# Sigmoid-of-sines attention layer: TensorE's side work cut into single matmuls, half a quad's PV moved, image writes spread

## What was changed

The angle sets stay at three sets of two banks. The other work of TensorE between them is now cut finer: one head of one piece per set (`attend` takes a list of heads), one matmul of the four that make the values, and the key and query projections in two halves of the columns each. The first quad's piece t waits for sigmoid G + t of the half row; the second quad's first two pieces (EARLY) are issued right after its last sigmoid, ahead of the next half row's fourth angle set; the other two go, one head at a time, behind sets 3 to 10. The image of row 0 is written in parts in steps 10 to 14 of the first stage, with row 0's first two pair loads in steps 13 and 14, and the sync engine's first-stage loop is unrolled. The second normalisation of the first stage moves from ScalarE to VectorE, with a wait of TensorE's transposes for the copy that frees their bank.

```diff
+                    if copied and not (isinstance(row, int) and row < 2):
+                        pe.wait_ge(copied, row - 1)
...
-            def attend(b, q, t):
+            def attend(b, q, t, heads=range(G)):
                 bank = (BK_B, BK_A)[q % QPH]
-                if t == 0:
-                    pe.wait_ge(b_sig, b * UNITS_ROW + G * (q + 1))
-                for g in range(G):
+                for g in heads:
...
-            PIECES = tuple(set_of(m * BLOCKS) for m in (2, 4, 5, 7))
-            VALUES_AT, KEYS_AT, QUERIES_AT = (set_of(m * BLOCKS) for m in (19, 27, 32))
+            EARLY = 2
+            PIECES_FROM = SETS
+            PIECES = [(t, g) for t in range(EARLY, TC) for g in range(G)]
+            VALUES_FROM, KEYS_FROM, QUERIES_FROM = (set_of(m * BLOCKS) for m in (18, 27, 32))
...
-                        if s in PIECES and not (first and half == 0):
-                            attend(pb, pq, PIECES.index(s))
+                        if PIECES_FROM <= s < PIECES_FROM + len(PIECES) and not (first and half == 0):
+                            t, g = PIECES[s - PIECES_FROM]
+                            attend(pb, pq, t, (g,))
...
+                            values(BK_A, nh, s - VALUES_FROM)
...
                     for t in range(TC):
+                        pe.wait_ge(b_sig, b * UNITS_ROW + half * UNITS + G + t)
                         attend(b, QPH * half, t)
+                    if half == 0 and not last:
+                        pe.wait_ge(b_xq, b + 2)
+                    elif not end:
+                        pe.wait_ge(b_v, n_half + 2)
+                    pe.wait_ge(b_sig, b * UNITS_ROW + (half + 1) * UNITS)
+                    for t in range(TC if end else EARLY):
+                        attend(b, QPH * half + 1, t)
...
-                if isinstance(row, int) and row == B - NS:
-                    write_image(0, 0)
-                    write_image(0, 1)
+                if row == IMAGES_FROM:
+                    write_queries(0, 0)
+                if row == IMAGES_FROM + 1:
+                    write_keys(0, 0)
+                if row == IMAGES_FROM + 2:
+                    write_keys(0, 1)
+                if row == IMAGES_FROM + 3:
                     sp.wait_ge(b_cst, IMAGE_CONSTS * 16)
                     sp.wait_ge(s_ones, 5)
                     load_pair(0, 0)
+                if row == IMAGES_FROM + 4:
                     load_pair(0, 1)
-
+                    write_image(0, 1)
+            IMAGES_FROM = 10
...
-                            (4, normalise(hn, lambda j: x1t[j], 1, a_n2)),
...
+            def normalise_x1(row, turn, j):
+                dve.wait_ge(m_rstd[1], row + 1)
+                for t in range(TC):
+                    last = nc.vector.tensor_scalar(hn[j][:, t, :], x1t[j][:, t, :], mv[:, j, 1, t, 0:1], rstd[:, j, 1, t:t + 1],
+                                                   ALU.subtract, ALU.mult)
+                last.then_inc(a_n2, 1)
```

More of the change, by code:

```diff
@@ L254, in pipelined @@
                         work(step - lag, (step - lag) // NS, (step - lag) % NS)
[L255 to L258, removed]
+            if peeled < B // NS:
+                with eng.Fori(peeled, B // NS) as i:
+                    for j in range(NS):
+                        for lag, work in stages:
+                            work(i * NS + (j - lag), i + (j - lag) // NS, (j - lag) % NS)
             for step in range(B, B + max(lag for lag, _ in stages)):
@@ L387, in first_hT, with write_queries @@
                     sp.dma_start(hT[:, :], hT_d[0]).then_inc(b_h, 16)
-            def write_image(n, part):
+            def write_queries(n, part):
                 heads = slice(part * H // 2, (part + 1) * H // 2)
@@ L398, in write_image, with write_keys @@
                     sp.dma_start(q_d[heads, HD * at:HD * (at + 1)].rearrange("h r f l -> h r (f l)"), src).then_inc(b_img[part], 16)
+            def write_keys(part, c):
+                heads = slice(part * H // 2, (part + 1) * H // 2)
+                rows_p = slice(part * P // 2, (part + 1) * P // 2)
+                for at, n_k in ((0, 2 * c), (1, 2 * c), (2, 2 * c + 1)):
+                    sp.dma_start(k_d[heads, c, HD * at:HD * (at + 1), :],
+                                 k_sp[rows_p, n_k, :].bitcast(F32)).then_inc(b_img[part], 16)
+            def write_image(n, part):
+                write_queries(n, part)
                 for c in range(2):
-                    for at, n_k in ((0, 2 * c), (1, 2 * c), (2, 2 * c + 1)):
-                        sp.dma_start(k_d[heads, c, HD * at:HD * (at + 1), :],
-                                     k_sp[rows_p, n_k, :].bitcast(F32)).then_inc(b_img[part], 16)
+                    write_keys(part, c)
             def load_pair(n, pair):
@@ L418, in load_pair, with first_images @@
                                  k_d[2 * pair + a].rearrange("c r l -> (c r) l")).then_inc(b_ld[slot], 16)
-            def first_pairs(row, turn, j):
-                if isinstance(row, int) and row == B - NS:
-                    write_image(0, 0)
-                    write_image(0, 1)
+            def first_images(row, turn, j):
+                if row == IMAGES_FROM:
[5 more added lines that the diff above has]
+                if row == IMAGES_FROM + 3:
                     sp.wait_ge(b_cst, IMAGE_CONSTS * 16)
@@ L427, in first_pairs @@
                     load_pair(0, 0)
+                if row == IMAGES_FROM + 4:
                     load_pair(0, 1)
+                    write_image(0, 1)
+            IMAGES_FROM = 10
             pipelined(sp, ((0, load_x), (0, load_rest), (0, store_image_constants), (4, store_x1), (6, store_hT),
-                           (6, first_hT), (4, first_pairs)))
+                           (6, first_hT), (0, first_images)), peeled=B // NS)
             for slot in range(QPH):
@@ L582, in spread_tables, with transposes @@
                                  start=True, stop=True).then_inc(s_wps, 1)
-            def transposes(src, bank, ready, done):
+            def transposes(src, bank, ready, done, copied=None):
                 def work(row, turn, j):
                     pe.wait_ge(ready, row + 1)
+                    if copied and not (isinstance(row, int) and row < 2):
+                        pe.wait_ge(copied, row - 1)
                     for t in range(TC):
@@ L607, in feed_forward, with project, project_keys, project_queries @@
                 return work
[L609 to L623, removed]
+            def project(bank, n, part, done):
+                cols = slice(part * L // 2, (part + 1) * L // 2)
+                mm = nc.tensor.matmul(ps[:, bank, cols], wqk[:, n, :], hT[:, cols], start=True, stop=True)
+                if part == 1:
+                    mm.then_inc(done, 1)
+            def project_keys(b, part):
+                if part == 0:
+                    pe.wait_ge(b_h, (b + 1) * 16)
+                project(BK_B, 1, part, b_kps)
+            def project_queries(part):
+                project(BK_A, 0, part, b_qps)
+            def values(bank, half, t):
+                mm = nc.tensor.matmul(ps[:, bank, VH * t:VH * (t + 1)], hT[:, P * t:P * (t + 1)],
+                                      wvT[:, VH * half:VH * (half + 1)], start=True, stop=True)
+                if t == TC - 1:
+                    mm.then_inc(b_vps, 1)
             def first_projections(row, turn, j):
@@ L628, in first_projections @@
                     pe.wait_ge(s_tables, 1)
-                    project_keys(0)
-                    project_queries(0)
-                    values(V_FIRST, 0)
+                    for part in range(2):
+                        project_keys(0, part)
+                    for part in range(2):
+                        project_queries(part)
+                    for t in range(TC):
+                        values(V_FIRST, 0, t)
             pipelined(pe, ((2, feed_forward(A_FF, a_c1, a_ff)),
@@ L636, in _ @@
                            (1, spread_tables),
-                           (4, transposes(hn, A_TR, a_n2, a_t2)),
+                           (4, transposes(hn, A_TR, a_n2, a_t2, a_c2)),
                            (0, first_projections)), peeled=2)
@@ L665, in attend @@
                                           start=(t == 0), stop=(t == TC - 1))
-                if t == TC - 1:
-                    mm.then_inc(b_pv, 1)
-            PIECES = tuple(set_of(m * BLOCKS) for m in (2, 4, 5, 7))
-            VALUES_AT, KEYS_AT, QUERIES_AT = (set_of(m * BLOCKS) for m in (19, 27, 32))
+                    if t == TC - 1 and g == G - 1:
+                        mm.then_inc(b_pv, 1)
+            EARLY = 2
+            PIECES_FROM = SETS
+            PIECES = [(t, g) for t in range(EARLY, TC) for g in range(G)]
+            VALUES_FROM, KEYS_FROM, QUERIES_FROM = (set_of(m * BLOCKS) for m in (18, 27, 32))
             def row(b, first, last):
@@ L680, in row @@
                         angle_set(b, half, s)
-                        if s == PIECES[0]:
```

(39 more changed lines are left out.)

## The computation

```python
x = x + 0.5 * ffn(layernorm(x))                     # x: 16 rows of 512 tokens x 128
h = layernorm(x); q, k, v = (16 heads of 8) of h
sim = q @ k.T / sqrt(8) / (abs(temperature) + 0.1)
scores = 0
for fi, freq in enumerate((31, 37, 41, 43, 47)):
    scores = scores + alpha[:, fi] * sin(2 * pi * sim / freq + phi[:, fi])
w = sigmoid(scores); w = w / (sum(w, -1) + 1e-10)
x = x + layernorm((w @ v) @ Wo.T + bo) * gamma + beta
x = x + 0.5 * ffn(layernorm(x))                     # ffn: tanh(h @ W1 @ W2 @ W3 + bias)
```

## Baseline

| what | value |
|---|---|
| time, median of 3 | 3248.76 us |
| profiled execution, its own time / its span | 3249.53 / 3247.7 us |
| ScalarE (ACT) busy | 3070.8 us, 95% |
| VectorE (DVE) busy | 2664.1 us, 82% |
| TensorE (PE) busy | 2347.6 us, 72% |
| sines (L822) busy, idle before them | 2356.7 us, 37.6 us, of which 36.5 us for PE's angles |
| sigmoids (L829) busy | 488.0 us |
| granted TensorE clock, mean of the span | 0.907 |
| granted TensorE clock, 525 to 530 us / 530 to 535 us | 0.72 / 1.00 |
| ACT busy of 50 us, 100 to 150 us | 14.87 us |
| DMA, 100 to 150 us | 203 GB/s, busy share 0.69 |

### Profiler output for the unedited kernel

The page is one execution under the profiler, slowest core; times in us unless marked ns, Lnnn a source line. Parts: engine busy times, 40 slices in busy tenths (PEclk is TensorE's granted clock), DMA queues, the critical chain, the costliest instruction groups (busy, mean ns, idle before and its releaser), DMA issues.

```text
span 3247.7 us, 33777 instructions
## 1 busy us (share of the span) xinstructions
PE 2347.6 (72%) x8129; PEld 1027.5 (32%) x8129; DVE 2664.1 (82%) x2158; ACT 3070.8 (95%) x3222; POOL 110.1 (3%) x153
## 2 busy tenths in 40 slices
PE   5477777777777777777777777777777777777767
PEld 4233322223233232323332233323333232233235
DVE  6298787878898787879978787889878787997767
ACT  5599999999999999999999999999999999999966
POOL 3100000000000000000000000000000000000025
PEclk8699999999999999989999998999999899999966
DMA  3535244344434343443524434343434344352233
GB/s 119 176 84 142 67 111 99 96 106 97 121 81 125 75 108 94 110 101 86 144 64 116 96 94 106 96 121 82 125 78 103 94 111 100 87 143 61 61 103 107
DMA packets 95470, 332.25 MB, mean 102 GB/s; under 512 B 24059, under 2 KB 25090, under 8 KB 72706
## 3 DMA queue, kind: packets, MB, share of 16 engines
q1 hardware_dynamic: 95362, 331.24, 40.9%
HBM read 223.42 MB, written 107.74 MB: 102 GB/s over the span
## 4 chain that ended last, share of the span: by engine, by line
ACT 48%; issue 33%; PE 11%; DVE 3%; SPq 2%; ACTq 1%; DMA 1%; POOL 1%; DVEq 0%; POOLq 0%
ACT sins L822 35%; ACT acc L829 10%; PE ps L653 6%; PE ps L663 3%; DVE acc L1032 2%; ACT L822 1%; ACT L829 1%; ACT acc L781 1%; ACTq L820 1%; SPq L401 1%; PE ps L604 1%; PE ps L589 1%; PE ps L727 1%; PE ps L595 0%; POOL sins L748 0%
## 5 line engine op out<-in xcount | busy, mean ns | idle before, releaser
L822 ACT ACTIVATE sins<-ps 128x1024 f32<-128x1024 f32 x2560 | 2356.7, 1362 | 37.6 <-PE ps L653 36.5
L653 PE MATMUL ps<-qt,kt 128*128 128x512 f32 x5120 | 1844.5, 454 | 570.5 <-ACT sins L822 513.4
L1032 DVE SCALAR_TENSOR_TENSOR acc<-acc,ratio,sins 128x2048 f32<-128x2048 f32 x768 | 1748.0, 2343 | 0.0
L653 PEld LDWEIGHTS ps<-qt,kt 128*128 128x128 f32 x5120 | 805.8, 193 | 1666.3 <-ACT sins L822 1535.6
L1032 DVE SCALAR_TENSOR_TENSOR acc<-sins,ratio 128x2048 f32<-128x2048 f32 x256 | 589.7, 2344 | 335.7 <-ACT sins L822 335.3
L663 PE MATMUL ps<-acc,v_s 128*32 128x512 f32 x2048 | 330.1, 765 | 247.1 <-ACT acc L829 247.1
L829 ACT ACTIVATE acc<-acc,alpha_s 128x2048 f32<-128x2048 f32 x256 | 488.0, 1989 | 0.4
L663 PEld LDWEIGHTS ps<-acc,v_s 128*32 128x32 f32 x2048 | 60.5, 132 | 424.0 <-ACT acc L829 244.6
L1041 DVE COPY o_sb<-ps 128x512 f32<-128x512 f32 x64 | 44.0, 687 | 167.5 <-PE ps L663 167.5
L759 POOL TENSOR_TENSOR acc<-acc,gb_bc 128x512 f32<-128x512 f32 x16 | 20.7, 1294 | 3019.6 <-DMA acc<-x_scratch 3019.3
L781 ACT ACTIVATE acc<-acc,sins 128x128 f32<-128x128 f32 x192 | 77.6, 485 | 29.8 <-POOL sins L750 29.8
(11 more groups left out here) (93 smaller groups left out, 515.9 us busy)
## 6 DMA issues: line engine op xcount, KB each, us to landing
qt<-q_image SPq DMA_DIRECT2D x512, 320.0 KB, 5.8
q_image<-q_hi SPq DMA_DIRECT2D x64, 640.0 KB
kt<-k_image SPq DMA_DIRECT2D x256, 128.0 KB, 6.8
k_image<-k_sp SPq DMA_DIRECT2D x192, 128.0 KB
q_image<-q_lo SPq DMA_DIRECT2D x32, 640.0 KB
acc<-in_L_attn_x SPq DMA_DIRECT2D x16, 256.0 KB, 2.8
x_scratch<-acc SPq DMA_DIRECT2D x16, 256.0 KB, 3.1
hT_scratch<-acc SPq DMA_DIRECT2D x16, 256.0 KB, 3.1
```

What stands on the lines that cost most here:

```text
L653: mm = nc.tensor.matmul(ps[:, (s % SETS) * BANKS_SET + i, :], kt[:, slot, a, P * kb:P * (kb + 1)], qt[:, slot, f, :], start=True, stop=True)
L822: act.activation(ring[:, at:at + hi - lo, :], ps[:, bank:bank + hi - lo, :], ACT.Sin, scale=-TWO_PI_DOWN).then_inc(b_sin, 1)
L1032: ins = nc.vector.scalar_tensor_tensor(out=acc[:, unit, :], in0=before, scalar=ratio[:, h, f - 1:f], in1=sins[:, m % SINS, :], op0=ALU.mul ...
```

## Timing with the edit

Change in run time: +3.2%.

The changed kernel takes 3354.62 us (median of 4, 3351.92 to 3358.17) against 3248.71 us before (median of the 4 runs of this comparison): a ratio of 1.0324, 95% interval 1.0306 to 1.0342. It is slower by 106 us, outside the predicted range.

A forecast was written before the change was run, and what follows sets the result against it. The prediction took ScalarE's sines and sigmoids to bound the attention stage: 3249 us, less 30 for the holes between sines and 16 for an earlier first sine, gives 3203 us, with 3190 to 3224 holding it 8 times in 10.

The forecast's parts named there:

- the price of a single head: Second quad's quarter pieces behind angle sets: 0.27 us each, about 1.0 us a set against 0.92, 0.6 us in all.
- The path to slower: TensorE stays at the lower clock through eight mixed sets, about 1.5 us each, giving about 3300 us; slower: 0.04.
- The gap after the fifth sine: In each half row, TensorE's order leaves ScalarE a hole, 0.90 us in the one shown; issuing PV pieces earlier takes 30 us off.
- The first stage: Ahead of the sines, starting the images about 30 us earlier lets the first sine start near 137 us, 16 us off.
- From the last sigmoid to the end: The kernel's tail after the attention stage: claimed to stay as it was, with no term in the sum.

## Afterwards

### Why the prediction was wrong

The prediction said 3203 us, 46 us faster: 30 us from the sine stage and 16 us from the first stage. The kernel became 106 us slower.

**The failed step: the price of a single head.** A PV piece is the product of four heads' weights with V over 128 keys. The change puts one head's PV matmul (one of the four that make a piece) behind each of eight angle sets of a half row. The prediction took a quarter of the piece's 1.07 us for it, 0.27 us, and so about 1.0 us for such a mixed set, against the 0.92 us in which ScalarE consumes one. In the trace a single head takes 1.05 us from start to end, 0.97 us from its start to that of the next matmul, and a mixed set 1.64 us. The four heads of a piece write output partitions 0 to 31, 32 to 63, 64 to 95 and 96 to 127 and were running side by side; cut apart, with angle matmuls between them, they run one after another. This is the main cause of the outcome: TensorE's busy time in PV rose from 330.1 to 522.3 us with the same matmuls, a half row has seven gaps between its sines instead of one, and the sines' idle plus busy time grew by 107.3 us.

Three changes to the kernel show it. With the last two pieces put back whole, and nothing else, it took 3205.1 us. With four visits of two PV matmuls each in a half row, it took 3266.5 us when the two wrote different groups of 32 partitions (visit 1.05 us) and 3370.6 us when they wrote the same one, and with it the same sums (visit 1.90 us). And with only the two last pieces cut into single heads in the kernel before, that kernel rose from 3249.5 to 3411.0 us. The Trainium skill, on the page "TensorE: Matmul & The Clock Gate", section "Measured speedup vs the span model", has tiles in different column groups overlapping, 2.38 times for three of M=32, N=512. This case agrees that they overlap, and by more: four heads take 1.07 us together, and four times the 1.05 us of one alone are 4.20 us, 3.9 times.

The row that could have warned was there. The page before gave 2048 PV records, 330.1 us busy at a mean of 765 ns each. Busy time per record is 161 ns; a mean length nearly five times that says that several ran at once. The angle matmuls had 454 ns of mean length on 360 ns of busy time, which is little overlap. Short stretches at full clock agree: a record of a whole piece and one of a single head both last about 605 ns, but the busy time per record is 137 ns in the first (1.1 us for 8) and 525 ns in the second (8.4 us for 16). The prediction used the piece's 1.07 us and never asked what one of its matmuls takes.

**The path to slower named the wrong cause.** It feared a lower TensorE clock through the mixed sets. The granted clock there was 1.00, the upper level. The figure that went with it, about 1.5 us a mixed set, was near the 1.64 us measured, but for another reason, and slower had a chance of only 4%.

**The gap after the fifth sine: the mechanism held, once the single heads were out of the way.** The prediction laid the gap to TensorE's order: it idled 4.72 us ahead of the half row's first new angle set and then worked at a lower clock (0.72 from 525 to 530 us) through the angle sets and a PV piece of 1.74 us. It took 30 us for closing the gap by issuing pieces earlier. With the last two pieces put back whole the idle time there is 0.41 us, the granted clock is 1.00 from 514 to 520 us, the piece takes 1.07 us, the sines wait 0.4 us in all instead of 37.6 us, and the half row falls from 92.5 to 91.3 us:

```profile
L862 ACT ACTIVATE sins<-ps 128x1024 f32<-128x1024 f32 x2560 | 2350.1, 1496 | 0.4
```

That the early pieces alone did this was not tried.

**The first stage: mis-sized.** The prediction let the first sine start at 137 us, 16 us sooner; it started at 151.8 us, 1.2 us sooner. It had seen that the second part of the image stands ahead of the last x load in the sync engine's order, and counted about 15 us of issue for it and some 20 us for the chain behind the load, which leaves about 117 us for the start of that chain. The issue took less, 7.6 us, and the chain took the 20 us (131.4 to 151.8 us). The term that was too small is the landing of the load: it was issued at 111.2 us, and the statistics that need it began at 131.4 us, 20 us later, where an x load lands in 2.9 us by the median. With the second part moved behind the last load, on top of the whole pieces, the first sine started 13.9 us sooner and the kernel took 3193.2 us, 11.9 us less than with whole pieces alone.

With the last two pieces put back whole, and nothing else, the kernel took 3205.1 us, near the number predicted, but that is luck, as the terms are others: its first sine starts at 150.2 us instead of 153.0, 2.8 us sooner where 16 were expected, and the sine stage gave 43.8 us where 30 were expected (2350.1 us busy and 0.4 us idle, against 2356.7 and 37.6). From the last sigmoid to the end, which the prediction left as it was, are 131.9 us against 130.0.

### What to carry to other kernels

Before a group of matmuls is cut up, ask what one of them takes alone: the four here write different groups of 32 output partitions, their time together is the time of one, and they must stay together. In a profile, compare the mean length of a matmul with its busy time divided by its count; a ratio well over one says that they overlap and can't be priced by division.

Work fitted between sets of a producer that must keep pace is paid once it exceeds the pace and has used up the sets in hand: here 1.64 us a set against 0.92 us. And a load issued behind megabytes of writes in one queue isn't priced by its own median: here it took 20 us instead of 2.9.

### What the runs showed of the hardware

- PV matmuls of a 128x32 weight and 512 columns in f32, at a granted clock of 1.00: 1.05 us for one, 1.05 us for two and 1.07 us for four in different groups of 32 output partitions, 1.90 us for two in the same group.
- Sines of 128x1024 start every 0.92 us when back to back (73.44 us for 80), but one alone lasts 1.02 us. Each gap between sines adds this 0.1 us to the busy time besides its own length: 2373.4 us busy with seven gaps a half row, 2350.1 us with none.
- A 256 KB load took 20 us behind 2.7 MB of writes in the same queue, against a median of 2.9 us, and still 11 us when issued before that part, behind the two pair loads.
- Issuing that load ahead of those writes moved the first sine from 150.22 to 136.36 us, with the same bytes in the queue.
